# Attention in two head halves threaded through the Q and Wo products, with the second mean taken from row sums of Wo

## What was changed

Heads are handled in two halves a (16 query heads each). The first half's scores, softmax and product with V stand between pieces of Q's second half; the second half's stand between pieces of Wo for the first half's heads. K is now projected ahead of Q, and its weights are loaded first. V is copied to both partition halves by ScalarE, in place of a matmul. ScalarE sums the rows of Wo into an extra column ahead of Wo, so that the first Wo piece holds 257 columns and gives the sum of the result; x1 less the mean is made while Wo runs, and each Wo piece is centred as it is added. POOL widens the int8 weights and splits lora_B. ScalarE rounds one of the four last context pieces. Twelve keep-warm matmuls stand ahead of the ctx product, and VectorE takes the statistics of x before its small scalar work.

```diff
-V_STEPS = [2, 1, 1, 1, 1, 1, 0, 1, 0, 0]
-WARM_0, WARM_1, WARM_S, WARM_2, WARM_3, WARM_4 = 2, 6, 1, 2, 0, 4
+WARM_A, WARM_B, WARM_0, WARM_1, WARM_2, WARM_3 = 9, 3, 2, 6, 2, 4
...
+WO_PIECES = [(0, 2 * P), (2 * P, 4 * P), (6 * P, 2 * P)]
+WO_PAD = 16
...
+        wo_row = raw[:, 0:KT * (WO_PAD + E)].rearrange("p (k n) -> p k n", k=KT)
+        wo, wo_sum = wo_row[:, :, WO_PAD:], wo_row[:, :, WO_PAD - 1]
...
+            wkv_v = wkvT.rearrange("(k p) n -> p k n", p=P)
+            for c in range(2):
+                sp.dma_start(wkv[:, 4 * c:4 * c + 4, :], wkv_v[:, 4 * c:4 * c + 4, :]).then_inc(s_wkv[c], 16)
             wq_v = wqT.rearrange("(k p) n -> p k n", p=P)
             for c in range(4):
                 h, kk = divmod(c, 2)
                 ks, ns = slice(4 * kk, 4 * kk + 4), slice(h * HALF, (h + 1) * HALF)
                 sp.dma_start(wq[:, ks, ns], wq_v[:, ks, ns]).then_inc(s_wq[c], 16)
-            wkv_v = wkvT.rearrange("(k p) n -> p k n", p=P)
-            for c in range(2):
-                sp.dma_start(wkv[:, 4 * c:4 * c + 4, :], wkv_v[:, 4 * c:4 * c + 4, :]).then_inc(s_wkv[c], 16)
             sp.dma_start(aTs[:, :, :], aT.rearrange("p (k n) -> p k n", k=KT)).then_inc(s_aT, 16)
...
+            u = unit(1, KT - 1)
+            for h, cols in halves():
+                act.wait_ge(s_ctx[KT - 1 + h], 16)
+                nc.scalar.activation(ctx_bytes[:, u * E:(u + 1) * E, 0][:, cols], raw[:, u * E:(u + 1) * E][:, cols],
+                                     ACT.Identity, scale=sc[:, 1:2], bias=par[:, Z2:Z2 + 1]).then_inc(s_u8a, 1)
...
+            def exponent(a, j):
+                act.wait_ge(s_sub, 2 * a + j + 1)
+                nc.scalar.activation(eS[:, a, 2 * j:2 * j + 2], sS[:, a, 2 * j:2 * j + 2], ACT.Exp,
+                                     scale=float(DH) ** -0.5).then_inc(s_exp, 1)
+            def take_pT(a, j):
+                act.wait_ge(s_pt, 2 * a + j + 1)
+                nc.scalar.activation(pT[:, a, 2 * j:2 * j + 2], PTP[j][:, :], ACT.Copy).then_inc(s_pT, 1)
+            def take_inverse(a):
+                act.wait_ge(s_rt, a + 1)
+                nc.scalar.activation(ripS[:, a], RIP[a][:, :], ACT.Copy).then_inc(s_rip, 1)
+            def sum_wo(k):
+                act.wait_ge(s_wo[k // 2], 16)
+                if k >= 2:
+                    act.wait_ge(s_ws, k - 1)
+                nc.scalar.activation(unused[k % 2], wo[:, k, :], ACT.Copy,
+                                     accum_out=wo_sum[:, k:k + 1]).then_inc(s_ws, 1)
+            take_queries(0)
+            act.wait_ge(s_v, 1)
+            act.wait_ge(s_nw, 8)
+            for b in range(B):
+                toks = slice(b * T, (b + 1) * T)
+                for x in range(2):
+                    nc.scalar.activation(v2[x * T:(x + 1) * T, b, :], VP[toks, 0:2 * P], ACT.Copy,
+                                         scale=rs[toks, 1, 4:5]).then_inc(s_v2, 1)
+            sum_wo(0)
+            exponent(0, 0)
+            take_pT(0, 0)
+            exponent(0, 1)
+            take_pT(0, 1)
+            sum_wo(1)
+            take_inverse(0)
+            for k in (2, 3, 4):
+                sum_wo(k)
+            take_queries(1)
+            for k in (5, 6):
+                sum_wo(k)
+            exponent(1, 0)
+            take_pT(1, 0)
+            exponent(1, 1)
+            take_pT(1, 1)
+            sum_wo(7)
+            take_inverse(1)
...
+            pool.wait_ge(s_qw, 16)
+            for h, cols in halves():
+                pool.wait_ge(s_q, h + 1)
+                for ks in (slice(0, 4), slice(4, 8)):
+                    nc.gpsimd.tensor_copy(qwf[:, ks, cols], qw8[:, ks, cols]).then_inc(s_qwf, 1)
+            pool.wait_ge(s_bT, 16 * (P // LORA_R))
+            nc.gpsimd.tensor_copy(bF[:, :], bTs[:, :]).then_inc(s_bh, 1)
+            pool.wait_ge(s_bh, 1)
+            for q in (1, 3):
+                rows = slice(q * P // 4, (q + 1) * P // 4)
+                nc.gpsimd.tensor_tensor(bF[rows, :], bTs[rows, :], bF[rows, :], ALU.subtract).then_inc(s_bF, 1)
...
+            def x2_centred(j):
+                at0, n = WO_PIECES[j]
+                cols = slice(at0, at0 + n)
+                skip = 1 if j == 0 else 0
+                dve.wait_ge(s_o, j + 1)
+                nc.vector.tensor_tensor(nrm[:, cols], WOP[j][:, skip:skip + n], x1c[:, cols], ALU.add).then_inc(s_x2, 1)
...
+            def normalise(a):
+                dve.wait_ge(s_c, a + 1)
+                dve.wait_ge(s_rip, a + 1)
+                for x in range(2):
+                    nc.vector.tensor_tensor(cT[:, 4 * a + x:4 * a + 4:2, :],
+                                            CTP[a][x][:, 0:2 * P].rearrange("p (m t) -> p m t", m=2),
+                                            ripS[:, a, x:G:2, :], ALU.mult).then_inc(s_cT, 1)
+            shift(0, 0)
+            shift(0, 1)
+            inverse_sums(0)
+            normalise(0)
+            dve.wait_ge(s_q, 2)
+            rotate(2, QP[:, :], qr[:, HALF:E], rot[:, HALF:E], 16)
+            shift(1, 0)
+            shift(1, 1)
+            inverse_sums(1)
+            normalise(1)
+            dve.wait_ge(s_o, 1)
+            nc.vector.tensor_scalar(mean[:, 2:3], WOP[0][:, 0:1], -1.0 / E, mean[:, 1:2],
+                                    ALU.mult, ALU.add).then_inc(s_mean, 1)
+            dve.wait_ge(s_mean, 2)
+            nc.vector.tensor_scalar(x1c[:, :], x1[:, :], mean[:, 2:3], None, ALU.add).then_inc(s_x1c, 1)
+            dve.wait_ge(s_x1c, 1)
+            x2_centred(0)
+            x2_centred(1)
+            split_low(0)
+            split_low(1)
+            x2_centred(2)
+            split_low(2)
             dve.wait_ge(s_bia, 16)
+            dve.wait_ge(s_x2, 3)
+            nc.vector.scalar_tensor_tensor(out=base[:, :], in0=nrm[:, :], scalar=mean[:, 2:3], in1=bia,
+                                           op0=ALU.subtract, op1=ALU.add).then_inc(s_x2b, 1)
             variance(2)
             newton(2)
@@ -615,15 +666,15 @@
                 cols = slice(at0, at0 + n)
                 dve.wait_ge(s_t, j + 1)
                 dve.wait_ge(s_xl, 2)
+                nc.vector.tensor_tensor(outs[:, cols], outs[:, cols], base[:, cols], ALU.add).then_inc(s_fin, 1)
...
+                    nc.tensor.matmul(spare[:, 0:HALF], warmb[:, 0:P], warmb[:, :], start=True, stop=True)
+            pe.wait_ge(s_wb, 1)
+            pe.wait_ge(s_bn, 2)
+            keep_warm(WARM_A, bank[7])
...
+            keep_warm(WARM_B, bank[7])
...
+            def output(a, j, k0, k1):
+                at0, n = WO_PIECES[j]
+                row0 = WO_PAD + at0
+                if j == 0:
+                    pe.wait_ge(s_ws, 4 * a + 4)
+                    row0, n = row0 - 1, n + 1
+                for k in range(4 * a + k0, 4 * a + k1):
+                    last = nc.tensor.matmul(WOP[j][:, 0:n], cT[:, k, :], wo_row[:, k, row0:row0 + n],
                                             start=(k == 0), stop=(k == KT - 1))
+                if 4 * a + k1 == KT:
+                    last.then_inc(s_o, 1)
+            def transpose_x2(j):
+                k, n = WO_PIECES[j][0] // P, WO_PIECES[j][1] // P
+                pe.wait_ge(s_x2, j + 1)
+                for m in range(n):
+                    last = nc.tensor.transpose(XT[2][j][:, m * P:(m + 1) * P], nrm[:, (k + m) * P:(k + m + 1) * P],
+                                               ident)
+                last.then_inc(s_nt, 1)
+            pe.wait_ge(s_mb, 1)
+            for h in range(2):
+                pe.wait_ge(s_x1, h + 1)
+                open_scores(h)
+            transpose_centred()
+            pe.wait_ge(s_wkv[0], 16)
+            for j, (k, n) in enumerate(PIECES[0:2]):
+                pe.wait_ge(s_nTa, j + 1)
+                project(KP[:, 0:2 * P], lambda k: wkv[:, k, 0:2 * P], k, k + n)
+            pe.wait_ge(s_nTb, 1)
+            pe.wait_ge(s_wkv[1], 16)
+            project(KP[:, 0:2 * P], lambda k: wkv[:, k, 0:2 * P], 4, KT).then_inc(s_k, 1)
+            pe.wait_ge(s_wq[0], 16)
+            queries(0, 0, 4)
+            pe.wait_ge(s_wq[1], 16)
+            queries(0, 4, KT).then_inc(s_q, 1)
+            pe.wait_ge(s_rk, 1)
+            for a in range(A):
+                last = nc.tensor.transpose(KTP[:, a * P:(a + 1) * P], kr[:, a * P:(a + 1) * P], ident)
+            last.then_inc(s_kt, 1)
+            project(VP[:, 0:2 * P], lambda k: wkv[:, k, 2 * P:4 * P], 0, KT).then_inc(s_v, 1)
+            pe.wait_ge(s_rk, 2)
+            transpose_queries(0)
+            pe.wait_ge(s_wq[2], 16)
+            queries(1, 0, 1)
+            for r in (2, 3):
+                open_scores(r)
+            pe.wait_ge(s_kT, 1)
+            pe.wait_ge(s_qT, 1)
+            scores(0)
+            queries(1, 1, 4)
+            transpose_exp(0, 0)
+            pe.wait_ge(s_wq[3], 16)
+            queries(1, 4, 5)
+            transpose_exp(0, 1)
+            queries(1, 5, 6)
+            pe.wait_ge(s_v2, 2 * B)
+            attend(0)
```

(232 more changed lines are left out.)

244 lines of the change are left out of this document (73 added, 171 removed).

## What the kernel has to compute

```python
def fake_quant(v, s, z):            # 0..255 steps
    return (clip(round(v / s + z), 0, 255) - z) * s

# x: (2, 64, 1024), ctx: (2, 1024, 1024), all weights 1024 wide
x = x + matmul(fake_quant(layernorm(x), s1, z1), fake_quant(ctx, s2, z2))

n = layernorm(x)                    # 32 query heads, 8 key/value heads of 32
q, k, v = n @ Wq.T, n @ Wk.T, n @ Wv.T
q, k = rope(q), rope(k)
x = x + (softmax(causal(q k / sqrt(32))) v) @ Wo.T

n = layernorm(x)
x = x + n @ (qweight * scales[:, None]).T + bias + 2 * (n @ lora_A.T) @ lora_B.T   # qweight is int8
```

## Baseline

| what | before |
|---|---|
| time, median of 3 runs | 99.02 us (98.95 to 99.11) |
| profiled execution: its time, its span | 99.45 us, 97.6 us |
| busy, of the span | TensorE 79.3 us, VectorE 54.8 us, ScalarE 30.5 us, POOL 10.6 us |
| chain that ended last | TensorE 73%, VectorE 14%, DMA 4%, ScalarE 4% |
| DMA up to about 58 us | 22.82 MB in all, mostly 380 to 420 GB/s |
| granted TensorE clock | full in all 40 slices |

### One profiled run, no edit

How to read it: one execution, slowest core, us unless ns; L and a number is a source line. 1 busy time by engine, 2 the same in 40 slices (tenths; PEclk the granted TensorE clock), 3 DMA queues, 4 the chain that set the end, 5 groups by cost and what they waited for, 6 DMA issues and landing times.

```text
span 97.6 us, 1325 instructions
## 1 busy us (share of the span) xinstructions
PE 79.3 (81%) x520; PEld 48.1 (49%) x525; DVE 54.8 (56%) x120; ACT 30.5 (31%) x52; POOL 10.6 (11%) x8
## 2 busy tenths in 40 slices
PE   0000059999999999999999988899999999899970
PEld 0000034454346444446875645435444886698960
DVE  5287999985855502504380399942300088682971
ACT  3200540000207800002030057814999910841000
POOL 7940079300000000000000000000000000000000
PEclk9999999999999999999999999999999999999999
DMA  1999999999999999999999997000000000000032
GB/s 22 316 397 420 415 404 418 406 410 386 377 387 389 386 386 386 383 406 411 408 408 368 380 228 208 25 0 0 0 0 0 0 0 0 0 7 0 0 134 81
DMA packets 9445, 22.82 MB, mean 234 GB/s; under 512 B 736, under 2 KB 2400, under 8 KB 9440
## 3 DMA queue, kind: packets, MB, share of 16 engines
q1 hardware_dynamic: 9152, 22.68, 63.4%
q10 hardware_dynamic: 288, 0.07, 0.3%
HBM read 22.22 MB, written 0.52 MB: 233 GB/s over the span
## 4 chain that ended last, share of the span: by engine, by line
PE 73%; DVE 14%; DMA 4%; ACT 4%; issue 2%; DVEq 0%
PE bank L689 21%; PE bank L820 14%; PE bank L658 14%; PE bank L833 8%; DMA par<-params_dram 4%; PE bank L780 3%; PE bank L638 3%; DVE ctxq L550 3%; DVE rmax L548 3%; PE bank L683 2%; PE bank L841 2%; PE bank L753 2%; ACT ctxq L351 1%; ACT q L316 1%; DVE stats L456 1%
## 5 line engine op out<-in xcount | busy, mean ns | idle before, releaser
L475 DVE TENSOR_SCALAR ctxq<-raw,sc,par 128x1024 uint8<-128x1024 f32 (+1 forms) x18 | 13.8, 830 | 1.7 <-DMA raw<-ctx_dram 1.7
L820 PE MATMUL bank<-raw,turned 128*128 128x256 f32 (+1 forms) x48 | 14.0, 452 | 0.1
L689 PE MATMUL bank<-wq,nT 128*128 128x512 f32 x32 | 14.0, 594 | 0.0
L658 PE MATMUL bank<-ctxq,shift_parts 128*64 128x512 f16 x64 | 11.5, 444 | 1.1 <-ACT q1T L319 1.1
L820 PEld LDWEIGHTS bank<-raw,turned 128*128 128x128 f32 x48 | 9.0, 190 | 4.9 <-issue 3.8
L645 PE MATMUL bank<-identb,q 128*128 128x128 bf16 x8 | 1.0, 308 | 12.1 <-ACT q L316 12.1
L689 PEld LDWEIGHTS bank<-wq,nT 128*128 128x128 f32 x32 | 6.0, 190 | 7.3 <-issue 7.2
L689 PE MATMUL bank<-wkv,nT 128*128 128x256 f32 x32 | 8.7, 395 | 0.0
L366 ACT ACTIVATE qwf<-raw 128x1024 fp32r<-128x1024 int8 x8 | 7.7, 1039 | 0.0
L586 DVE TENSOR_TENSOR bF<-bTs,bF 32x1024 fp32r<-32x1024 f32 x2 | 2.4, 1218 | 9.3 <-ACT bF L369 9.3
L658 PE MATMUL bank<-ctxq,q1T 128*64 128x512 f16 x32 | 7.1, 440 | 0.0
(11 more groups left out here) (108 smaller groups left out, 104.5 us busy)
## 6 DMA issues: line engine op xcount, KB each, us to landing
raw<-ctx_dram SPq DMA_DIRECT2D x7, 1024.0 KB, 12.5
wq<-wqT_dram SPq DMA_DIRECT2D x4, 1024.0 KB, 15.4
raw<-woT_dram SPq DMA_DIRECT2D x4, 1024.0 KB, 14.0
wkv<-wkvT_dram SPq DMA_DIRECT2D x2, 1024.0 KB, 15.7
raw<-ctx_dram SPq DMA_DIRECT2D x2, 512.0 KB, 18.2
raw<-qwT_dram SPq DMA_DIRECT2D x1, 1024.0 KB, 18.0
xs<-x_dram SPq DMA_DIRECT2D x1, 512.0 KB, 4.1
raw<-bias_dram SPq DMA_DIRECT2D x1, 512.0 KB, 19.8
```

The costliest lines, as they stand in the source:

```text
L475: nc.vector.tensor_scalar(to[:, cols], src[:, cols], sc[:, 1:2], par[:, Z2:Z2 + 1], ALU.mult, ALU.add).then_inc(s_u8, 1)
L658: last = nc.tensor.matmul(XP[h][toks, :], lhsT(toks), ctxq[:, at0:at0 + HALF], start=(k == 0 and n == 0), stop=(k == KT - 1 and n == 2))
L689: last = nc.tensor.matmul(dst, nT[:, k, :], weight(k), start=(k == 0), stop=(k == KT - 1))
L820: last = nc.tensor.matmul(WOP[j][:, 0:n], cT[:, k, :], wo[:, k, at0:at0 + n], start=(k == 0), stop=(k == KT - 1))
```

## Timing with the edit

Faster: a run takes 4.3% less time than it did.

The time fell from 98.98 us to 94.84 us (94.67 to 95.12, 4 runs): a ratio of 0.957, 95% interval 0.954 to 0.961, a gain of 4.1 us. The profiled span fell from 97.6 to 93.1 us.

A forecast was written before the change was run, and what follows sets the result against it. From 14 us on the kernel was taken as one TensorE stream with a few holes; closing them saves 2.0 + 1.4 + 0.4 + 1.5 = 5.3 us, giving 93.7 us, plus 0.4 us for weights: 94.1 us, range 92.3 to 96.5.

The forecast's parts named there:

- The ctx product: At the ctx product's start: keep-warm matmuls save the half-speed time, so it ends at about 26.6 us, not 28.59; 2.0 us.
- Weights just in time: At the weight loads: wq now queues behind wkv, so weights land just in time; an allowance of 0.4 us lost.
- The attention: Between first scores and Wo: 3.8 of 13.1 us are bubble; threading leaves 2.4 us open, saving 1.4 us.
- the spread of V: In the attention: dropping the spreading of the values saves 0.4 us more.
- The boundary between Wo and the FFN: Between Wo's end and the FFN: extra-column mean and centring under Wo leave only 0.9 us of transposes; 1.5 us saved.
- The way to the other side: Int8 weights on POOL: at 5.0 ns per column they need 41 us, FFN starts near 96, kernel about 111 us; slower 0.10.

## Review

### Why the prediction held, and where its sum did not

The forecast was 94.1 us (92.3 to 96.5), faster; measured were 94.84 us, down from 98.98. The main cause of the 4.1 us gain, the largest single one, is one that the forecast did not name: in the kernel before, a full-width keep-warm matmul stood ahead of each of the last three groups of the attention product with V, and kept these groups from overlapping. With those three matmuls moved together ahead of the groups, and nothing else changed, the kernel before took 96.97 us: 2.0 us of the 4.1. The three groups' 24 matmuls took 1.09 us in place of 3.01 us. In the kernel after, nothing stands between the groups; the reverse, a keep-warm matmul put back between them there, was not run. The hidden layernorm boundary is the second cause: taken out of the kernel after, it cost 3.06 us; against the boundary of the kernel before it is worth 1.7 us by the traces. The new order of the loads took 1.27 us back.

This fits a rule of the Trainium skill. Its page "TensorEngine Tiling (Array Packing)", under Key Properties, says that different tiles run independently, and that a change of the tiling mode drains TensorE. A product with V is made of 64x32 tiles and a keep-warm matmul is 128x128; the 1.09 us against 3.01 us agree with that.

- **The ctx product (forecast: 2.0 us from a warm TensorE).** Mostly wrong. The low speed was there (1.07 us for four matmuls against 0.60 us), and the early matmuls did cure it. But the forecast let the product end at 26.6 us, by the landing of the context near 25 us, and the last context was rounded only at 26.53 us, with twelve matmuls, 1.42 us, still to come: the product ended at 27.94 us, against 28.52 us before. The step that failed took the whole of the slow matmuls for time at the end, though the data would have ended the product only 0.4 to 0.6 us sooner. Without the twelve early matmuls the product, which now begins 1.0 us earlier, ended at 27.98 us, and the kernel took 95.11 us, the same within the spread. So the 0.6 us that the first projection did start earlier do not need the warm matmuls; the earlier start and the context piece rounded by ScalarE are left for it, and they were not run apart.
- **Weights just in time (forecast: 0.4 us).** Mis-sized: 1.27 us. Q's first weights landed at 35.3 us, where K's matmuls, from 30.60 us on, could have been done by 34.1 us: V's of the same shape take 3.46 us. The new order of the loads thus cost more than the front had gained. The sum held a lump for the wait, and no landing time for any of these loads.
- **The attention (forecast: 1.4 us of closed bubbles and 0.4 us for the spread of V).** The entry was too small, and for the wrong reason. The forecast took 3.8 of the 13.1 us between the first scores and Wo for bubble, time without needed work. But TensorE was busy for 11.84 us of them: about 1.2 us were idle and some 1.6 us went to keep-warm matmuls. The product with V, 3.99 us in all, was read as needed work, and that is where the time lay. It went from 3.99 to 1.27 us, and the scores shrank by about 1.2 us (from 3.1 us in batches to two of 0.99 us). By an estimate from these entries, 2.7 + 1.2 + 0.4 + 1.7 (boundary) - 1.27 (weights) = 4.7 us against the 4.5 us found between the first projection and the FFN, so that all the rest, TensorE's other waits among it, did not shrink but grew by about 0.2 us. The threading is needed all the same: with Q's second half and Wo taken out of the two softmax chains the kernel took 110.23 us, above the 98.98 us of before. Whether halves with threading beat an undivided attention with the keep-warm matmuls moved and the boundary hidden was not run and stays open; 96.97 - 1.7 = 95.3 us, an estimate, leaves them little.
- **The boundary between Wo and the FFN (forecast: 1.5 us, all but the transposes).** Right: 2.37 us became 0.66 us, and 0.23 us of transposes moved into the FFN product, so 1.5 us by the forecast's own count.
- **The way to the other side (POOL at 5.0 ns per column: 111 us).** It did not come. POOL's casts took 2.0 us per 2048 columns, 1.0 ns per column, near the 0.9 ns of its memset in the kernel before, and were done at 65.8 us, 13.7 us ahead of the FFN.

So the sum held by luck, because two errors met: the front was forecast 2.0 - 0.4 = 1.6 us to the good and came out 0.7 us to the bad (0.60 - 1.27), and about 2 us more than forecast came from the attention.

### What to carry to other kernels

Look at what stands between groups of small-tile matmuls: a single full-width matmul, put there to keep the clock, can cost more than its own length (here three times as much again, 1.92 us for two of 0.32 us), so put such matmuls ahead of the whole batch. Before you warm an engine for a stage, look at what ends the stage and how far behind it the next limit stands; here, once the stage began earlier, it was the last data, and the speed at its start counted for nothing. When an order of loads is changed, work out when each load lands, by what stands ahead of it in the queue, and set that beside its first use, since a stage that was never late can become the one that waits.

### What the runs showed of the hardware that was not expected

- Eight matmuls of 64x32 tiles with 256 columns took 0.98 us between two full-width matmuls, 24 took 1.09 us and 32 took 1.10 us when nothing stood between them. The order of the groups made no difference: with 32 of 128 columns, 0.60 us with the groups innermost and 0.64 us with them outermost.
- With the filler taken out of the softmax chains, the granted clock fell from full to 0.5, at about 58.6 us, at the end of two waits of 2.17 and 1.21 us with 0.66 us of transposes between them, and came back only near 79 us, just ahead of the Wo product, so that the waits of one half slowed the next (four transposes of the second half took 1.13 us).
- POOL's pace depends strongly on the operation. From the page after:

```profile
L426 POOL CAST qwf<-raw 128x2048 fp32r<-128x2048 int8 x4 | 7.9, 2005 | 40.8 <-DMA raw<-qwT_dram 40.8
...
L421 POOL TENSOR_SCALAR x0r<-xs,rowsum 128x1024 f32<-128x1024 f32 x1 | 5.1, 5123 | 5.5 <-DVE rowsum L536 5.5
...
L432 POOL TENSOR_TENSOR bF<-bTs,bF 32x1024 fp32r<-32x1024 f32 x2 | 4.8, 2386 | 0.2
```

The cast takes 1.0 ns per column, the addition of one value per row (and of a zero, in the same instruction) 5.0 ns, and the subtraction of two tensors 2.3 ns (2386 ns; VectorE took 1218 ns for the same one in the kernel before). The Trainium skill, page "GPSIMD Engine Reference", section 4.1, puts one-input operations at about line rate and two-input ones at about twice VectorE's time; the cast and the subtraction agree, the addition at 5.0 ns does not, and no run here tells why.
